# Attention inside a fused layer: denominators spread over the key loop, scores in blocks of six, exponentials of three banks

### Which function is being tuned?

```python
qk = _conv1x1(x, w_qk, b_qk).reshape(B, h, 2 * d, N)
v4 = _conv1x1(x, w_v, b_v)
pe = _dwconv3x3(v4, w_pe, b_pe)
v = v4.reshape(B, h, d, N)
q, k = (qk[:, :, :d, :], qk[:, :, d:, :])
attn = jnp.einsum('bhdi,bhdj->bhij', q, k) * SCALE
attn = jax.nn.softmax(attn, axis=-1)
out = jnp.einsum('bhdj,bhij->bhdi', v, attn)
out = out.reshape(B, C, H, W)
return _conv1x1(out + pe, w_proj, b_proj)
```

### What was edited?

- Denominators: key tiles 8, 11, 14 and 17 (before: the last four) are multiplied with ones directly, each right behind its values; VectorE adds the other 14. The two accumulators of a chunk are multiplied with ones in the first two periods of the next chunk (at the end of an image's last chunk, at once), so there are two sets of them, and the reciprocal of a chunk follows the fourth add of the next one.
- Scores go in blocks of six, TensorE runs nine ahead: six scores, two value tiles, six scores, one value tile, one denominator group.
- Each exponential is of three banks.
- ScalarE, not VectorE, copies the output out of PSUM, behind the first three exponentials of the next chunk.

```diff
--- before.py
+++ after.py
@@ -455,13 +455,16 @@
         BANKS = 6
         RING = 6
         TILES = NT * HG
-        SIZES = (1, 2, 3)
-        AHEAD = 7
-        ORDER = "SSSSSPSSSSSSSPP"
-        DIRECT = 4
+        SIZES = (3,)
+        AHEAD = 9
+        ORDER = "SSSSSSPPSSSSSSPD"
+        GROUPS = NT // ORDER.count("P")
+        DIRECT = (8, 11, 14, 17)
         ACCS = 2
-        ADDED = NT - DIRECT
-        ADDS = ADDED - ACCS
+        ADDED = [kt for kt in range(NT) if kt not in DIRECT]
+        ADDS = len(ADDED) - ACCS
+        RECIPROCAL_AT = 4
+        COPY_AT = 3
         TAPS = 9
         PART = 384
         PARTS_OF_KEYS = N // PART
@@ -478,13 +481,14 @@
         op_end = op_first[1:] + [TILES]
 
         def adds_until_free(kt):
-            return kt + 1 if kt < ACCS else kt - ACCS + 1
+            at = ADDED.index(kt)
+            return at + 1 if at < ACCS else at - ACCS + 1
 
         k_sb = [k_first, sb("ak", [P, HG, N], F32R)]
         v_sb = [v_first, sb("av", [P, NT, P])]
         q_sb = [q_first, sb("aq", [P, HG, QW], F32R)]
         probs = sb("aprobs", [P, RING * HG, QW])
-        sums = sb("asums", [P, ACCS, HG, QW])
+        sums = sb("asums", [P, 2, ACCS, HG, QW])
         mx = sb("amx", [P, KEY_UNITS, HG * BLOCKS])
         top = sb("atop", [P, HG * BLOCKS])
         diag = sb("adiag", [P, HG, QW])
@@ -613,7 +617,6 @@
         @block.vector
         def _(dve):
             dve.sem_inc(max_done, 1)
-            dve.sem_inc(raw_done, 1)
             dve.sem_inc(den_done, 1)
             dve.sem_inc(conv_step, 1)
             dve.sem_inc(add_done, 1 + ADDS)
@@ -648,18 +651,26 @@
                                                        top[0:rows, h * BLOCKS + j:h * BLOCKS + j + 1], None, ALU.mult)
                 last.then_inc(diag_done, 1)
 
-            def add_probs(b, cb, kt):
+            def add_probs(b, cb, at):
                 w, n = where(cb)[3], b * CPB + cb
-                slot, acc = kt % RING * HG, kt % ACCS
+                kt, acc = ADDED[at], at % ACCS
+                total = sums[:, cb % 2, acc, :, 0:w]
+                slot = kt % RING * HG
                 dve.wait_ge(exp_done, 3 + n * OPS + op_of[kt * HG + HG - 1] + 1)
-                if kt < 2 * ACCS:
+                if at < 2 * ACCS:
+                    start = ADDED[at - ACCS] % RING * HG
+                    first = probs[:, start:start + HG, 0:w]
                     dve.wait_ge(den_mm, 1 + n)
-                    start = (kt - ACCS) % RING * HG
-                    first = probs[:, start:start + HG, 0:w]
                 else:
-                    dve.wait_ge(add_done, 1 + ADDS + n * ADDS + kt - 2 * ACCS + 1)
-                    first = sums[:, acc, :, 0:w]
-                nc.vector.tensor_tensor(sums[:, acc, :, 0:w], first, probs[:, slot:slot + HG, 0:w], ALU.add).then_inc(add_done, 1)
+                    first = total
+                    dve.wait_ge(add_done, 1 + ADDS + n * ADDS + at - 2 * ACCS + 1)
+                nc.vector.tensor_tensor(total, first, probs[:, slot:slot + HG, 0:w], ALU.add).then_inc(add_done, 1)
+
+            def invert(b, cb):
+                w, n = where(cb)[3], b * CPB + cb
+                dve.wait_ge(den_mm, 2 + n + 1)
+                dve.wait_ge(scaled, 1 + n)
+                nc.vector.reciprocal(rden[:, 0:w], ps_d[:, 0:w]).then_inc(den_done, 1)
 
             def convolve(b, cb, step):
                 g, c, i, w = where(cb)
@@ -684,18 +695,14 @@
                 n = b * CPB + cb
                 if shifted:
                     take_maxima(b, cb)
-                for kt in range(ACCS, ADDED):
-                    add_probs(b, cb, kt)
-                for step in range(6):
+                for at in range(ACCS, len(ADDED)):
+                    add_probs(b, cb, at)
+                    if cb and at == ACCS + RECIPROCAL_AT - 1:
+                        invert(b, cb - 1)
+                for step in range(TAPS):
                     convolve(b, cb, step)
-                dve.wait_ge(pv_done, 7 + (n + 1) * NT)
-                dve.wait_ge(o_stored[i], 1 + (b * (CPB // 2) + cb // 2) * 16)
-                nc.vector.tensor_copy(o_sb[:, i, 0:w], ps_o[:, 0:w]).then_inc(raw_done, 1)
-                for step in range(6, TAPS):
-                    convolve(b, cb, step)
-                dve.wait_ge(den_mm, 1 + n + 1)
-                dve.wait_ge(scaled, 1 + n)
-                nc.vector.reciprocal(rden[:, 0:w], ps_d[:, 0:w]).then_inc(den_done, 1)
+                if cb == CPB - 1:
+                    invert(b, cb)
 
             def attend(shifted):
                 with dve.Fori(0, B) as b:
@@ -711,34 +718,50 @@
         @block.scalar
         def _(act):
             act.sem_inc(exp_done, 3)
+            act.sem_inc(raw_done, 1)
 
             def exponentials(b, cb, ops):
                 w, n = where(cb)[3], b * CPB + cb
                 for o in ops:
                     t, end = op_first[o], op_end[o]
                     for kt in sorted({t // HG, (end - 1) // HG}):
-                        if kt >= RING:
-                            act.wait_ge(pv_done, 7 + n * NT + kt - RING + 1)
-                            act.wait_ge(add_done, 1 + ADDS + n * ADDS + adds_until_free(kt - RING))
+                        act.wait_ge(pv_done, 7 + n * NT + kt - RING + 1)
+                        old, before = (kt - RING, 0) if kt >= RING else (kt + NT - RING, 1)
+                        if old in DIRECT:
+                            act.wait_ge(direct_mm, 1 + len(DIRECT) + (n - before) * len(DIRECT) + DIRECT.index(old) + 1)
                         else:
-                            act.wait_ge(pv_done, 7 + n * NT + kt - RING + 1)
-                            if kt + NT - RING < ADDED:
-                                act.wait_ge(add_done, 1 + n * ADDS + adds_until_free(kt + NT - RING))
-                            else:
-                                act.wait_ge(direct_mm, 1 + n)
+                            act.wait_ge(add_done, 1 + ADDS + (n - before) * ADDS + adds_until_free(old))
                     act.wait_ge(score_mm, 1 + n * OPS + o + 1)
                     slot = t % (RING * HG)
                     nc.scalar.activation(probs[:, slot:slot + end - t, 0:w], ps_s[:, t % BANKS:t % BANKS + end - t, 0:w], ACT.Exp,
                                          scale=SCALE).then_inc(exp_done, 1)
 
-            with act.Fori(0, B) as b:
+            def copy_output(b, cb):
+                g, c, i, w = where(cb)
+                act.wait_ge(pv_done, 7 + (b * CPB + cb + 1) * NT)
+                act.wait_ge(o_stored[i], 1 + (b * (CPB // 2) + cb // 2) * 16)
+                nc.scalar.activation(o_sb[:, i, 0:w], ps_o[:, 0:w], ACT.Identity).then_inc(raw_done, 1)
+
+            def one_batch(b, final):
                 for cb in range(CPB):
-                    exponentials(b, cb, range(OPS))
+                    exponentials(b, cb, range(COPY_AT, OPS))
+                    if cb < CPB - 1:
+                        exponentials(b, cb + 1, range(COPY_AT))
+                    elif not final:
+                        exponentials(b + 1, 0, range(COPY_AT))
+                    copy_output(b, cb)
+
+            exponentials(0, 0, range(COPY_AT))
+            with act.Fori(0, B - 1) as b:
+                one_batch(b, False)
+            one_batch(B - 1, True)
 
         @block.tensor
         def _(pe):
-            for counter in (max_mm, score_mm, direct_mm, den_mm):
+            for counter in (max_mm, score_mm):
                 pe.sem_inc(counter, 1)
+            pe.sem_inc(den_mm, 2)
+            pe.sem_inc(direct_mm, 1 + len(DIRECT))
             pe.sem_inc(pv_done, 7)
             pe.wait_ge(consts_set, 3)
 
@@ -788,20 +811,33 @@
                                             probs[:, kt % RING * HG + h, 0:w], start=(kt == 0), stop=(kt == NT - 1))
                 last.then_inc(pv_done, 1)
 
-            def denominators(b, cb):
+            def direct(b, cb, kt):
                 w, n = where(cb)[3], b * CPB + cb
-                pe.wait_ge(den_done, 1 + n)
-                for kt in range(ADDED, NT):
-                    for h in range(HG):
-                        last = nc.tensor.matmul(ps_d[h * HD:(h + 1) * HD, 0:w], ones[:], probs[:, kt % RING * HG + h, 0:w],
-                                                start=(kt == ADDED), stop=False)
+                if kt == DIRECT[0]:
+                    pe.wait_ge(den_done, 1 + n)
+                for h in range(HG):
+                    last = nc.tensor.matmul(ps_d[h * HD:(h + 1) * HD, 0:w], ones[:], probs[:, kt % RING * HG + h, 0:w],
+                                            start=(kt == DIRECT[0]), stop=False)
                 last.then_inc(direct_mm, 1)
-                pe.wait_ge(add_done, 1 + ADDS + (n + 1) * ADDS)
-                for a in range(ACCS):
-                    for h in range(HG):
-                        last = nc.tensor.matmul(ps_d[h * HD:(h + 1) * HD, 0:w], ones[:], sums[:, a, h, 0:w],
```

(32 more changed lines are left out.)

### What did one profiled run look like?

How to read it: one execution, slowest core, us unless ns; L and a number is a source line. 1 busy time by engine, 2 the same in 40 slices (tenths; PEclk the granted TensorE clock), 3 DMA queues, 4 the chain that set the end, 5 groups by cost and what they waited for, 6 DMA issues and landing times. The chain is left out here.

```text
span 3116.3 us, 53439 instructions
## 1 busy us (share of the span) xinstructions
PE 2774.0 (89%) x17655; PEld 1723.6 (55%) x17655; DVE 2318.2 (74%) x3202; ACT 1669.0 (54%) x2323; POOL 483.8 (16%) x317
## 2 busy tenths in 40 slices
PE   5885799999999999999999996899992989899973
PEld 5775544444444444444444443676662888888862
DVE  5664589998899988999999995567663666666653
ACT  2442577877778777787777873344430222222212
POOL 1321211110111101111111111013332000000026
PEclk9997899999999999999999998999985999999985
DMA  5667442331423314233142112543312222222226
GB/s 172 219 229 217 143 95 58 70 83 40 94 60 70 83 40 92 61 70 83 40 101 52 40 37 84 182 121 107 97 46 74 67 68 67 68 67 68 67 76 194
DMA packets 179094, 288.54 MB, mean 93 GB/s; under 512 B 19512, under 2 KB 157312, under 8 KB 173696
## 3 DMA queue, kind: packets, MB, share of 16 engines
q1 hardware_dynamic: 171904, 266.15, 31.5%
q0 software_dynamic: 6912, 18.88, 1.9%
HBM read 166.63 MB, written 108.92 MB: 88 GB/s over the span
## 5 line engine op out<-in xcount | busy, mean ns | idle before, releaser
L731 ACT ACTIVATE aprobs<-ass 128x960 f32<-128x960 f32 (+5 forms) x1440 | 1223.3, 957 | 343.3 <-PE ass L773 343.2
L662 DVE TENSOR_TENSOR asums<-asums,aprobs 128x1920 f32<-128x1920 f32 (+1 forms) x400 | 831.5, 2149 | 0.0
L2340 ACT ACTIVATE erelu<-eph,eb 128x480 f32<-128x480 f32 x192 | 127.1, 662 | 524.7 <-PE eph L2425 495.3
L787 PE MATMUL aso<-aprobs,v_first 128*32 128x480 f32 (+1 forms) x2880 | 329.6, 560 | 0.0
L787 PE MATMUL aso<-aprobs,av 128*32 128x480 f32 (+1 forms) x2880 | 328.1, 558 | 0.0
L607 POOL TENSOR_TENSOR ao<-ao,arden 128x480 f32<-128x480 f32 (+1 forms) x40 | 100.9, 2523 | 1345.0 <-DVE arden L698 1345.0
L2438 PE MATMUL epy<-ew,ehid 128*120 128x256 f32 x2304 | 286.9, 287 | 11.9 <-DVE ey L2384 11.9
L2438 PEld LDWEIGHTS epy<-ew,ehid 128*120 128x120 f32 x2304 | 281.5, 188 | 13.5 <-DVE ey L2384 13.4
L2425 PE MATMUL eph<-ext,ew 128*128 128x480 f32 x1152 | 258.4, 384 | 10.3 <-DVE ew L2354 6.2
L773 PE MATMUL ass<-q_first,k_first 128*128 128x480 f32 (+1 forms) x864 | 228.8, 396 | 19.7 <-issue 16.1
L2425 PEld LDWEIGHTS eph<-ext,ew 128*128 128x128 f32 x1152 | 218.4, 191 | 43.6 <-issue 11.0
(11 more groups left out here) (198 smaller groups left out, 3260.8 us busy)
## 6 DMA issues: line engine op xcount, KB each, us to landing
ew_in<-w SPq DMA_DIRECT2D x16, 1024.0 KB, 9.5
slots<-fzeros SPq DMA_DIRECT2D x18, 640.0 KB, 6.7
ex<-slots SPq DMA_DIRECT2D x24, 480.0 KB, 6.0
results<-ey SPq DMA_DIRECT2D x24, 480.0 KB, 4.0
cx<-x SPq DMA_DIRECT2D x4, 2304.0 KB, 9.1
v_tok<-cvt SPq DMA_DIRECT2D x24, 384.0 KB, 2.5
qh<-chi SPq DMA_DIRECT2D x24, 384.0 KB, 2.5
kh<-chi SPq DMA_DIRECT2D x24, 384.0 KB, 3.1
```

Source lines behind the costliest of these rows:

```text
L662: nc.vector.tensor_tensor(sums[:, acc, :, 0:w], first, probs[:, slot:slot + HG, 0:w], ALU.add).then_inc(add_done, 1)
L731: nc.scalar.activation(probs[:, slot:slot + end - t, 0:w], ps_s[:, t % BANKS:t % BANKS + end - t, 0:w], ACT.Exp, scale=SCALE).then_inc(exp ...
L787: last = nc.tensor.matmul(ps_o[h * HD:(h + 1) * HD, 0:w], v_sb[g][:, kt, h * HD:(h + 1) * HD], probs[:, kt % RING * HG + h, 0:w], start=(k ...
L2340: nc.scalar.activation(relu[:, f % 2], ps_h[f % 4][:, 0:RW], ACT.Relu, bias=b1_sb[:, e, f:f + 1]).then_inc(relu_done, 1)
```

### How fast was the old version?

| | before |
|---|---|
| median of 3 runs | 3117.75 us (3113.72 to 3119.56) |
| profiled execution, its own time | 3118.37 us |
| span of the profile | 3116.3 us |
| TensorE (PE) busy, whole span | 2774.0 us, 89% |
| VectorE (DVE) busy | 2318.2 us, 74% |
| ScalarE (ACT) busy | 1669.0 us, 54% |
| first and last exponential start at | 359.1 and 1906.1 us |
| 900 to 1100 us: PE, DVE, ACT busy | 199.99, 182.12, 158.64 us of 200 |
| granted TensorE clock, 900 to 1100 us | 1.00 |
| ScalarE waiting for scores, whole stage | 343.2 us, 248 times |
| mean weight load of a score | 0.188 to 0.190 us |
| convolution, 480 wide: first tap; mean of the other eight | 0.523 us; 0.690 us (all widths) |

### What happened to the run time?

Faster: a run takes 0.92% less time than it did.

| | before | after |
|---|---|---|
| median | 3117.75 us | 3090.25 us (5 runs, 3081.18 to 3093.84) |
| ratio, 95% interval | | 0.9908 [0.9883, 0.9933] |
| span of the profile | 3116.3 us | 3088.5 us |
| first value matmul of the attention | 363.35 us | 365.27 us |
| GpSimd's first work of the next stage | 1919.26 us | 1886.91 us |

The kernel became 27.5 us faster. In the profiles the attention stage ends 32.4 us earlier; the rest, whose code is the same, took 4.5 us more. Over the six profiles of this study that rest took 1190.5 to 1203.1 us, so the 4.5 us are scatter.

What follows compares the result with a forecast made beforehand. TensorE was taken to bound the attention stage. 1.3 us less per chunk over forty chunks, eight of them narrower, gave about 49 us, less some 5 for late exponentials: 3,073 us, range 3,055 to 3,102.

Steps and rivals of the forecast that it cites:

- TensorE's wait for freed banks: In TensorE's steady attention loop: about 0.19 us per period is waiting for freed banks, and this wait can go.
- Denominators: Chunk's end: the 4.83 us return as about 0.8 us in each period and by themselves gain nothing.
- Blocks of six: TensorE's score blocks: six should take 1.48 us, making the period 6.44 us and six periods 38.6 us.
- the size of the wait: Block of seven scores: 1.86 us measured, 1.67 explained by two more weight loads of 0.19, so about 0.19 us waiting.
- late exponentials: ScalarE's exponentials that come just too late for a score block's second half: some 5 us allowed off the gain.
- the feared other side: VectorE: adds stretched to 2.7 us by GpSimd set a 41.6 us chunk, about 3,185 us in all; slower had 0.09.

### Why was the prediction right, and where it was too large?

The forecast was 3,073 us with 3,055 to 3,102 as its range; 3090.25 us was measured. Direction and mechanism (TensorE's wait for freed banks) held; the gain was 27.5 us instead of 45.

**The main cause.** Before the change TensorE's scores, in every block of seven, reached a bank that ScalarE's three-bank exponential had not left yet. The profile before shows it in a block of seven that starts at 1161.80 us: the exponential ends at 1162.54 us, and the fourth weight load starts at 1162.59 us, 0.28 us after the third has ended.

```profile
1161.17 1.37 ACT L731 ACTIVATE aprobs<-ass 128x1440 f32<-128x1440 f32 x1
1161.80 0.51 PEld L773 LDWEIGHTS ass<-q_first,k_first 128*128 128x128 f32 x3 [0.79 <-ACT aprobs L731]
1162.59 0.73 PEld L773 LDWEIGHTS ass<-q_first,k_first 128*128 128x128 f32 x4 [0.28 <-ACT aprobs L731]
```

With the exponentials cut to half their columns and nothing else changed for TensorE, the seven loads of such a block run without that pause:

```profile
1004.23 1.39 PEld L775 LDWEIGHTS ass<-q_first,ak 128*128 128x128 f32 x7 [0.79 <-ACT aprobs L733]
```

The block fell from 1.87 to 1.72 us and a 480-wide chunk from 39.88 to 39.03 us, and the 39 distances between the chunks of the four images became 36.7 us shorter in sum. The changed kernel has the same matmuls, its blocks of six show no such pause in the steady loop, and its chunk takes 38.88 us; its 39 distances are 37.94 us shorter. So about 0.85 of the 1.0 us per chunk is that wait; no run isolates the other 0.15.

**Denominators: right, as far as it was run.** The prediction said that the 4.83 us at a chunk's end would come back as about 0.8 us in each of six periods and gain nothing. With the denominators spread, each group behind the two value tiles, but the old blocks of five and seven kept, the chunk took 39.91 us and the kernel 3123.38 us, 1.0021 [1.0008, 1.0034] of the time before. ScalarE's visible 5.39 us gap at the chunk's end was no loss, because TensorE worked through it.

**Blocks of six: not enough by themselves.** The prediction let blocks of six remove the wait. That they do so only with the spread denominators between them it had not said. With blocks of six, three-bank exponentials and the denominators at the chunk's end, a chunk took 41.73 us, 1.85 more than before. The first chunk of each image in the changed kernel shows it too, since it has no older accumulators to multiply in its first two periods. TensorE's timeline there:

```profile
1127.38 1.57 PE L796 MATMUL ass<-q_first,k_first 128*128 128x480 f32 x6
1128.88 1.01 PE L810 MATMUL aso<-aprobs,v_first 128*32 128x480 f32 x8
1129.82 0.93 PE L796 MATMUL ass<-q_first,k_first 128*128 128x480 f32 x3
1131.03 0.91 PE L796 MATMUL ass<-q_first,k_first 128*128 128x480 f32 x3 [0.28 <-ACT aprobs L736]
1131.87 1.82 PE L810 MATMUL aso<-aprobs,v_first 128*32 128x480 f32 x16
```

The fourth score of a block reuses the bank of the fourth score of the block before, which ScalarE frees only after two exponentials. With a single value tile between the blocks there are 2.44 us from block to block (1127.38 to 1129.82), and the second half of the block starts 1.21 us after the first (1129.82 to 1131.03), where a block without a wait has 0.76. A denominator group behind that tile makes it 3.24 us, and the wait is gone. With the group moved behind the two value tiles, where there was time enough already, the chunk took 42.21 us and the kernel 3214.22 us.

Whether blocks of six are needed at all stays open, and so does what they do without the three-bank exponentials. The old blocks of five and seven with the denominator group behind the single value tile were not run. By the times of single blocks they could have gained as much. In the kernel before, the three-bank exponential ends 2.97 us after the block of five begins (1159.57 to 1162.54 us). With a group of 0.80 us behind the value tile of 0.94, and the fourth weight load 0.55 us into a block of seven without a wait, that load would come 1.28 + 0.94 + 0.80 + 0.55 = 3.57 us after the block of five begins, when its bank is free. The period would then be five scores, one value tile with a group, seven scores without a wait and two value tiles: 1.28 + 1.74 + 1.72 + 1.74 = 6.48 us, as in the changed kernel. This is an estimate from these traces; no run shows it.

**The step that failed: the size of the wait.** The prediction took a further score at its weight load's 0.19 us, so that seven without a wait would take 1.67 us and the wait 0.19. Measured without the wait they take 1.72 us: a further score costs about 0.22 us (1.28 for five, 1.72 for seven, the difference halved), and the wait was 0.15. Blocks of six are 1.50 us instead of 1.48, the period 6.48 instead of 6.44, and the gain of a wide chunk 1.0 instead of 1.3 us. Summed over the chunks the forecast was 49 us, or 44 after its allowance of 5 us for late exponentials; 37.94 us was measured, late exponentials included. That is some 6 of the 17 us by which the whole gain fell short.

**What else is missing.** The prediction had set aside 5 us for exponentials that come too late. That this was nearly met is luck, for nothing had been worked out: in the steady loop there are none, and in the first chunk of each image the wait of 0.57 us in two periods takes back 1.1 us, 4.6 us in all. Two terms were left out. The first value matmul comes 1.9 us later (363.35 to 365.27 us), though the first score starts at 358.3 us in both: it stands behind 15 scores instead of 12 and their three-bank exponentials. And the stage's end costs 3.7 us more, by VectorE's order of work, as its timeline and TensorE's show at the end of the changed kernel's last chunk:

```profile
1874.69 5.15 DVE L689 SCALAR_TENSOR_TENSOR aconv<-avc,awpe,aconv 128x376 f32<-128x376 f32 x8
1879.76 2.55 DVE L673 RECIPROCAL arden<-asd 128x384 f32<-128x384 f32 x1
```

```profile
1874.77 1.47 PE L827 MATMUL asd<-asums,aones 128*32 128x384 f32 x16
```

TensorE's last denominators end at 1876.24 us, the reciprocal starts 3.5 us later, when the convolution is through; before the change it started 0.1 us behind them (1912.03 and 1912.11 us):

```profile
1910.56 1.47 PE L802 MATMUL asd<-asums,aones 128*32 128x384 f32 x16
1912.11 2.56 DVE L698 RECIPROCAL arden<-asd 128x384 f32<-128x384 f32 x1 [0.43 <-PE asd L802]
```

So 37.94 - 1.92 - 3.67 = 32.35 us is what the stage gained. The 4.5 us that the rest took more lies within scatter: unchanged code took between 1190.5 and 1203.1 us there in six profiles. That makes the 27.8 us between the profiled spans.

**VectorE: the feared other side did not come.** The prediction's strongest rival was that GpSimd's work would stretch VectorE's adds to 2.7 us, so that VectorE would set a chunk of 41.6 us. Its adds into the accumulators slowed only from 2.22 to 2.32 us on average, and it still waits about 2.3 us in a chunk of 38.88. The output copy, now on ScalarE, takes 0.58 us of a gap of 0.60 us there; the next exponential starts no later than elsewhere.

### What carries over to other kernels?

Two engines that pass buffers to each other are balanced block by block, not by their totals: here the order of three kinds of TensorE work changed a chunk from 38.9 to 42.2 us with no work added. Work that seems to leave another engine idle is worth moving only if the engine that sets the pace waits somewhere, and it belongs into the shortest stretch between a buffer's use and its reuse. To size such a wait, make the other engine quick and leave the pacing one alone: half-width exponentials gave 0.15 us per period directly, where reading it off block lengths had given 0.19.

### What was not expected of the hardware?

- A further score within a block costs about 0.22 us, against weight loads of 0.19 us. The step from score to score is therefore not the load's duration; the trace shows pauses of about 0.03 us between the loads of a block.
- A change between scores (128 columns of the array) and values (32 columns, four side by side) seems to cost TensorE time: five scores take 1.28 us, 0.18 more than 5 x 0.22, and one value tile alone 0.94, where a denominator group behind it adds 0.80. By these rows a change there and back is worth about 0.3 us, an estimate, and there are twelve per chunk in either kernel. The Trainium skill, "TensorEngine Tiling (Array Packing)", section "Key Properties", states that changing the tiling mode drains TensorE. The surplus agrees with it; no run here changed the number of changes.
- In the fourth image, whose code stands apart from the loop over the first three, a wide chunk took 0.4 to 0.6 us more in three variants (42.80 instead of 42.21 us with the group behind two value tiles) but only 0.02 us more in the changed kernel. What causes it stays open.
